# Mixture of experts: rows sorted into blocks of one expert, behind the attention of all sequences

**Profiler page.** The page is one execution under the profiler, slowest core; times in us unless marked ns, Lnnn a source line. Parts: engine busy times, 40 slices in busy tenths (PEclk is TensorE's granted clock), DMA queues, the critical chain, the costliest instruction groups (busy, mean ns, idle before and its releaser), DMA issues. The chain is left out here.

```text
span 2886.5 us, 60625 instructions
## 1 busy us (share of the span) xinstructions
PE 2716.6 (94%) x20768; PEld 2444.7 (85%) x20768; DVE 2249.9 (78%) x5404; ACT 1422.1 (49%) x3042; POOL 1502.9 (52%) x1272
## 2 busy tenths in 40 slices
PE   4999999999999999999999999669999998999989
PEld 3899989998999899989998998558888887888878
DVE  5777887788777877787778777568887887888876
ACT  2555555555555455545554554446364463635432
POOL 6555565556555555565556556425353352534432
PEclk8999999999999999999999999769999999999999
DMA  5100010001000100010000020332222222221222
GB/s 121 50 15 15 19 51 15 15 19 51 15 15 19 44 17 20 12 51 15 15 19 21 15 77 15 116 111 68 75 63 66 70 61 64 69 76 57 68 69 84
DMA packets 57107, 134.12 MB, mean 46 GB/s; under 512 B 7329, under 2 KB 22817, under 8 KB 56865
## 3 DMA queue, kind: packets, MB, share of 16 engines
q1 hardware_dynamic: 55328, 126.84, 13.6%
q0 software_dynamic: 1536, 4.20, 0.8%
HBM read 90.38 MB, written 14.94 MB: 36 GB/s over the span
## 5 line engine op out<-in xcount | busy, mean ns | idle before, releaser
L298 POOL TENSOR_TENSOR hid_lo<-hid,hid_hi 128x512 fp32r<-128x512 f32 x384 | 504.0, 1320 | 64.8 <-ACT hid_hi L390 61.0
L385 ACT ACTIVATE hid<-ps_hid,b 128x512 f32<-128x512 f32 x384 | 264.5, 689 | 446.8 <-PE ps_hid L36 410.3
L1133 POOL TENSOR_TENSOR e_act_lo<-e_act_f,e_act_hi 128x512 fp32r<-128x512 f32 x144 | 187.7, 1304 | 535.2 <-ACT e_act_hi L1184 531.9
L34 PE MATMUL ps_hid<-w_hi,hid_lo 128*128 128x256 f32 x1536 | 444.1, 289 | 3.6 <-POOL hid_lo L298 3.6
L36 PE MATMUL ps_hid<-w_hi,hid_hi 128*128 128x256 f32 x1536 | 436.4, 284 | 0.0
L35 PE MATMUL ps_hid<-w_lo,hid_hi 128*128 128x256 f32 x1536 | 436.3, 284 | 0.0
L320 POOL TENSOR_TENSOR rs<-ve,minus_half 128x1 f32<-128x1 f32 x192 | 131.6, 686 | 523.8 <-DVE ve L587 523.8
L34 PE MATMUL ps_hid<-h1T_hi,w_lo 128*128 128x512 f32 x768 | 309.8, 403 | 11.6 <-issue 8.7
L35 PE MATMUL ps_hid<-h1T_lo,w_hi 128*128 128x512 f32 x768 | 305.6, 398 | 0.0
L34 PEld LDWEIGHTS ps_hid<-w_hi,hid_lo 128*128 128x128 f32 x1536 | 296.9, 193 | 5.9 <-POOL hid_lo L298 4.1
L36 PE MATMUL ps_hid<-h1T_hi,w_hi 128*128 128x512 f32 x768 | 301.4, 392 | 0.0
(11 more groups left out here) (221 smaller groups left out, 7983.4 us busy)
## 6 DMA issues: line engine op xcount, KB each, us to landing
e_w_lo<-lower SPq DMA_DIRECT2D x144, 384.0 KB, 3.0
hraw<-state SPq DMA_DIRECT2D x48, 512.0 KB, 2.9
w_raw<-in_w SPq DMA_DIRECT2D x12, 1024.0 KB, 10.3
w_raw<-in_moe SPq DMA_DIRECT2D x18, 384.0 KB, 3.8
lower<-e_w_lo SPq DMA_DIRECT2D x18, 384.0 KB, 2.6
out<-e_acc SPq DMA_DIRECT2D x8, 512.0 KB, 4.2
hidden<-state SPq DMA_DIRECT2D x7, 512.0 KB, 3.5
x_tok<-hidden SPq DMA_DIRECT2D x7, 512.0 KB, 4.8
```

Of the source, the lines that this page charges most:

```text
L34: pe.matmul(out, a[1], b[0], start=first, stop=False)
L298: pool.tensor_tensor(hid_lo[:, f, :], hid[f % 2][:, :], hid_hi[:, f, :].bitcast(F32), ALU.subtract).then_inc(hid_lo_ready, 1)
L385: act.activation(hid[f % 2][:, :], ps_hid[f % 2][:, :], ACT.Relu, bias=b1[:, f:f + 1]).then_inc(hid_ready, 1)
L1133: pool.tensor_tensor(lo[:, :], act_f[:, :], hi[:, :].bitcast(F32), ALU.subtract).then_inc(act_lo, 1)
```

**Timings so far.**

| what | value |
|---|---|
| median of three runs | 2877.2 us |
| the profiled execution, its own time and its span | 2888.68 us, 2886.5 us |
| granted TensorE clock, mean of the span | 0.973 of full |
| busy: PE, DVE, ACT, POOL | 2716.6, 2249.9, 1422.1, 1502.9 us |
| last store of an encoder result to `hidden` issued at | 1822.7 us |
| stores of `out`: first and last issued at | 2057.0 and 2883.1 us |
| chip-queue DMA (q1) | 126.84 MB at 13.6% of 16 engines |
| DMA issued by GpSimd with row indices (q0) | 4.20 MB at 0.8% of 16 engines |

**Reference program.**

```python
h = encoder(x)                      # 6 layers, 8 sequences of 512 tokens, D = 256
h = h + attention(_layernorm(h))    # 16 heads of 16, keys within 32 of the query
x = _layernorm(h).reshape(-1, 256)  # 4096 tokens
scores = sigmoid(x @ w_gate.T)      # 16 experts in 4 groups
...                                 # the 2 best groups, in them the 4 best experts: idx
w = take(scores, idx); w = w / (w.sum(-1) + 1e-6)
combine = (one_hot(idx, 16) * w[..., None]).sum(1)
g, u = silu(einsum('th,efh->tef', x, w1_e)), einsum('th,efh->tef', x, w3_e)   # F = 128
routed = einsum('tef,ehf,te->th', g * u, w2_e, combine)
return h + routed + swiglu(x, w1_s, w3_s, w2_s)   # shared: as two more experts of F = 128
```

**Modification.** The first encoder layers also write zeros to two buffers of 80 blocks of 128 rows in memory. Attention and gate of all eight sequences run first, 64 units of (128 queries, 8 heads) one behind another without a loop; the low parts of the experts' weights stay in SBUF. The sums of the softmax come from matmuls with ones and divide the output after the product with the values; before, ScalarE summed, and GpSimd divided the probabilities. For each half of the tokens (2048, a set) VectorE works out a row for each of a token's four choices, so that every block of 128 rows holds one expert's tokens only, and GpSimd scatters the normalized tokens to these rows (64 indirect DMAs of 128 rows a set). Then 80 steps of two blocks each turn, multiply and store, the expert read from a register; GpSimd gathers the four result rows of a token, and VectorE weights and adds them. 32 steps for the shared experts come last.

```diff
-SLOTS = SHARED + EXPERTS
-GATE_OPS = 25
-GATE_PARTS = 6, 15, 17, 19, GATE_OPS
+SETS, SEQS = 2, 4
+TILES = SEQS * TT
+BLOCKS = 80
+PAIRS = SETS * BLOCKS // 2
+GATE_PARTS = 6, 15, 20, 24, 34
+ROUTE_PARTS = 6, 25, 48
...
+            def divide(w, n):
+                dve.wait_ge(oT_ps, 8 * w + n + 1)
+                wait(dve, oT_lo, 8 * w + n - 1)
+                dve.reciprocal(inv[:, :], ps_sum).then_inc(inv_ready, 1)
+                dve.wait_ge(inv_ready, 8 * w + n + 1)
+                dve.tensor_tensor(oT_f[n % 2][:, :], ps_o, inv[:, :], ALU.mult).then_inc(oT_ready, 1)
...
+            def send(n):
+                w, i, j = n // (TT * TOP), n // TOP % TT, n % TOP
+                if n == 0:
+                    pool.wait_ge(rows_ready, 1)
+                if i == 0 and j == 0:
+                    pool.wait_ge(to_go_in[w % 2], 16 * (w // 2 + 1))
+                scatter(pool, sorted_x[0], route, 0, TT * w + i, j, to_go[w % 2][:, i, :]).then_inc(gone[w % 2], 16)
...
+            for slot in range(FIRST_SLOT, LAST_SLOT + 1):
+                if unit(slot):
+                    score(*unit(slot))
...
+                if unit(slot - 2):
+                    turn_probs(*unit(slot - 2))
...
+                if unit(slot - 3):
+                    mix(*unit(slot - 3))
...
+def routed(nc, ins, both, route, signals, sorted_x, sorted_z, y_dram, h_dram, out):
...
+            for t in range(SETS * TILES):
...
+                for j in range(TOP):
+                    pool.indirect_dma_start(
+                        out=back[t % 3][:, j, :], out_offset=None, in_=sorted_z[t // TILES],
+                        in_offset=bass.IndirectOffsetOnAxis(ap=route.row[:, t // TILES, t % TILES, j:j + 1],
+                                                            axis=0)).then_inc(back_in[t % 3], 16)
...
+            def load_experts(b):
+                _, values = nc.values_load_multi_w_load_instructions(
+                    route.expert[0:1, b:b + 4], engines=[mybir.EngineType.PE], min_val=0, max_val=EXPERTS - 1)
...
+            def up(q):
...
+                for i in range(2):
+                    sl = slice(i * P, (i + 1) * P)
+                    for k in range(KD):
+                        m = passes(pe, ps_h[q % 2][:, i, :, :].rearrange("p w f -> p (w f)"), (hi[:, k, sl], lo[:, k, sl]),
+                                   weights(q, i, slice(k * D, (k + 1) * D)), k == 0, k == KD - 1)
...
+            load_experts(0)
+            for q in range(-1, STEPS + 2):
+                if q >= 0 and q % 2 == 0 and 2 * q + 4 < SETS * BLOCKS:
+                    load_experts(2 * q + 4)
+                if q + 1 < STEPS and not shared_of(q + 1):
+                    turn_rows(rows_of(q + 1))
+                if 0 <= q < STEPS:
+                    up(q)
+                if 0 <= q - 1 < STEPS:
+                    turn_act(q - 1)
+                if 0 <= q - 2 < STEPS:
+                    down(q - 2)
```

More of the change, by code:

```diff
@@ L57, in __init__, with load_expert, encoder @@
         self.gate_raw = flat[:, 0:KD * EXPERTS]
-        self.expert_raw = [flat[:, 512:1280], flat[:, 1280:2048],
-                           self.w2_raw[:, 0:3, :].rearrange("p k d -> p (k d)")]
-def encoder(nc, ins, both, state, hidden):
+        self.expert_raw = [flat[:, 512:1280], flat[:, 1280:2048]]
+def load_expert(sp, ins, e, raw, done):
+    for which in range(2):
+        sp.dma_start(raw[:, 0:2 * D].rearrange("p (k w f) -> p w k f", k=KD, w=2)[:, which, :, :],
+                     ins["moe"][:, e, which * D:which * D + D].rearrange("p (k f) -> p k f", k=KD)).then_inc(done, 16)
+    sp.dma_start(raw[:, 2 * D:3 * D], ins["moe"][:, e, 2 * D:3 * D]).then_inc(done, 16)
+def encoder(nc, ins, both, state, hidden, sorted_x):
     ctx = ExitStack()
@@ L216, in _, with clear_x, loads @@
             bias1(0)
-            def loads(t0):
+            def clear_x(g, n):
+                sp.dma_start(sorted_x[g][bass.ds(n, 1), :, :, :].rearrange("n p a d -> p (n a) d"),
+                             both.zeros[:, :].unsqueeze(1).broadcast_to([P, CLEAR, D])).then_inc(x_cleared, 16)
+            def loads(t0, clear=None):
                 load_h(t0 + 8, 0, 3)
@@ L233, in _ @@
                 weights(l)
-                loads(t0)
+                loads(t0, 2 * l - 2)
                 load_h(t0 + 28, 1, 0)
@@ L876, with __init__ @@
 PAIR = 2 * HD
-GATE_OPS = 25
-GATE_PARTS = 6, 15, 17, 19, GATE_OPS
-APART = 12
+SETS, SEQS = 2, 4
+TILES = SEQS * TT
+BLOCKS = 80
+PAIRS = SETS * BLOCKS // 2
+CLEAR = 8
+LATE = 11
+GATE_PARTS = 6, 15, 20, 24, 34
+GATE_OPS = GATE_PARTS[-1]
+ROUTE_PARTS = 6, 25, 48
+ROUTE_OPS = ROUTE_PARTS[-1]
+FIRST_SLOT, ROUTE_SLOT, SCATTER_SLOT = -5, 8 * SEQS + 13, 8 * SEQS + 17
+LAST_SLOT = 8 * SEQS * (SETS - 1) + ROUTE_SLOT + 3
 def window(b):
     return min(max(QB * b - HALF, 0), T - WIN)
-def experts(nc, ins, both, hidden, out):
-    lower = nc.dram_tensor("lower", [SLOTS, P, 3 * D], F32)
+class Route:
+    def __init__(self, nc, ctx):
+        self.w_hi = ctx.enter_context(nc.sbuf_tensor("r_w_hi", [P, EXPERTS, 3 * D], F32R))
+        self.w_lo = ctx.enter_context(nc.sbuf_tensor("r_w_lo", [P, EXPERTS, 3 * D], F32R))
+        self.row = ctx.enter_context(nc.sbuf_tensor("r_row", [P, SETS, TILES, TOP], U32))
+        self.weight = ctx.enter_context(nc.sbuf_tensor("r_weight", [P, SETS, TILES, TOP], F32))
+        self.expert = ctx.enter_context(nc.sbuf_tensor("r_expert", [P, SETS * BLOCKS], I32))
@@ L898, in experts, with scatter, attention @@
+def scatter(pool, rows, route, g, t, j, src):
+    return pool.indirect_dma_start(out=rows, out_offset=bass.IndirectOffsetOnAxis(ap=route.row[:, g, t, j:j + 1],
+                                                                                 axis=0), in_=src, in_offset=None)
+def attention(nc, ins, both, route, outer, hidden, sorted_x, y_dram, h_dram):
     ctx = ExitStack()
@@ L949, in experts @@
[L949 to L969, removed]
@@ L970, in experts @@
-        lo_stored, lo_in = [sem(f"lo_stored{i}") for i in range(3)], [sem(f"lo_in{i}") for i in range(3)]
+        g_rank, g_sum = sb("g_rank", [P, TT, GROUPS]), sb("g_sum", [P, TT])
+        taken, share = sb("taken", [P, TILES, EXPERTS]), sb("share", [P, TILES, EXPERTS])
+        earlier = sb("earlier", [P, TILES + 1, EXPERTS])
+        count = sb("count", [P, EXPERTS], F32R)
+        steps_i, blocks_i = sb("steps_i", [P, TILES], I32), sb("blocks_i", [P, BLOCKS], I32)
+        steps, blocks = sb("steps", [P, TILES]), sb("blocks", [P, BLOCKS])
@@ new lines, in attention @@
+        table, row_of = sb("table", [P, 16, 16]), sb("row_of", [P, TILES, EXPERTS])
+        below_i = table[:, 0:8, :].rearrange("p a b -> p (a b)").bitcast(I32)
+        n_blocks, first, end, base = (sb(n, [P, EXPERTS]) for n in ("n_blocks", "first", "end", "base"))
+        best, expert_f = sb("best", [P, TILES, 8]), sb("expert_f", [P, BLOCKS])
+        ps_s = ctx.enter_context(nc.psum_tensor("a_ps_s", [P, HC, P], F32))
+        ps_p = ctx.enter_context(nc.psum_tensor("a_ps_p", [P, HC, P], F32))
@@ new lines, in attention @@
+        ps_wo, ps_yT = ps_c[:, 0:D], ps_c[:, :].rearrange("p (k t) -> p k t", k=KD)
+        ps_gate = ps_c[:, 0:2 * EXPERTS].rearrange("p (i e) -> p i e", i=2)
+        ps_below, ps_all = ps_c[:, 0:EXPERTS], ps_c[:, EXPERTS:2 * EXPERTS]
+        consts_in, attn_in, raw_in = sem("consts_in"), both.attn_in, both.raw_in
+        x_in = [both.x_in, sem("x_in1"), sem("x_in2")]
+        y_stored, h_stored = sem("y_stored"), sem("h_stored")
+        to_go_in, gone = [sem(f"to_go_in{b}") for b in range(2)], [sem(f"gone{b}") for b in range(2)]
@@ L989, in experts, with gate_begin, active, unit @@
         yT_ps, yT_hi, yT_lo = sem("yT_ps"), sem("yT_hi"), sem("yT_lo")
[L990 to L996, removed]
+        gate_ps, gate_exp, step_done = sem("gate_ps"), sem("gate_exp"), sem("step_done")
+        count_ready, count_ps, rows_ready = sem("count_ready"), sem("count_ps"), sem("rows_ready")
+        signals = Signals(nc, outer)
         def wait(eng, sm, value):
-            if not isinstance(value, int) or value > 0:
+            if value > 0:
                 eng.wait_ge(sm, value)
[L1003 to L1026, removed]
+        def gate_begin(w):
+            return GATE_OPS * w + ROUTE_OPS * (w // SEQS)
+        def active(slot):
+            return [(w, slot - 8 * w) for w in range(BATCH) if -9 <= slot - 8 * w <= 20]
+        def unit(n):
+            return (n // UNITS, n % UNITS) if 0 <= n < UNITS * BATCH else None
         block = ctx.enter_context(nc.Block())
@@ L1054, in store_out @@
[L1054 to L1063, removed]
-                    load_raw(e + 3)
-                if e == 3:
-                    sp.wait_ge(hb_ready, 1)
-                    sp.wait_ge(xT_ps, 2)
-                    load_x(1)
@@ L1083, in _ @@
-            store_out(BATCH - 2)
-            for e in range(3, SLOTS):
-                load_low(BATCH - 1, e)
-            store_out(BATCH - 1)
```

(257 more changed lines are left out.)

862 lines of the change are left out of this document (445 added, 417 removed).

**After the run.** The kernel now needs 3.4% less time.

The kernel takes 2782.1 us with the change (median of four runs, 2776.5 to 2785.9) against 2878.0 us before (2877.1 to 2879.1): a ratio of 0.9655, 95% interval 0.9643 to 0.9667, 96 us less. The profiled execution after took 2776.54 us, a span of 2774.6 us, 112 us under the span before; the profiled execution before was some 10 us slower than its median, the one after 5.5 us faster, so the traces show a little more than the medians.

The account below looks back on a forecast made before the run. TensorE was taken to bound the kernel before behind the encoder; with the change, 55, 460, 45, 25, 370 and 15 us sum to 970, 87 us less than 1057. Forecast: 2790 us, between 2670 and 2920.

Parts of the forecast that it names:

- From the encoder's end to the first unit of the attention: Stretch behind the encoder, from 1830 us until the first attention unit: forecast at 55 us.
- Attention at 7.2 us per unit: Attention run alone: bounded by VectorE (masking, maxima, division, statistics, values, gate), 7.2 us with stalls, 460 us for 64 units.
- Draining, routing and loads: Between attention and expert steps: 45 us of draining and routing, 25 us of loads and low parts between the blocks.
- 112 steps at 3.3 us: Expert steps of two blocks: 2.2 us matmuls, perhaps 0.7 transposes, 0.4 reading the expert into registers; 370 us.
- Last gathers: End of the kernel, after the expert steps: last gathers forecast at 15 us.
- The sum: Everything behind the encoder: 970 us forecast with the change, 87 us less than the 1057 us before.
- The strongest way to the other side: Both new stages: clock 0.67, 8.5 us per attention unit; routed DMAs 460 us; end about 2960 us; slower overall 0.26.
- TensorE bounds the old order: Kernel before, behind the encoder: TensorE the bound, 124 of 130 us busy, VectorE 107; some 630 us of experts.

**Why the prediction was right.**

The forecast was 2790 us, faster; measured were 2782 us. The main cause: sorting the tokens by expert leaves 160 blocks of 128 rows, and 64 for the shared experts, in place of the 576 pairs of a token tile (128 tokens) and an expert that the old order computed, and the stage that computes them runs at TensorE's own pace. With each sorted block computed twice the kernel took 3000.4 us, 218 us more for 80 steps of two blocks, and away from the scatters and gathers TensorE was busy for 100 of 100 us. A pair of blocks costs 2.78 us; what did not double, waits and the reading of the experts, adds 0.38 us. The nearness of 8 us is partly luck, since errors of up to 36 us in the terms offset each other.

What this bought, and what it cost, by the traces. The old experts without attention beside them took 83.0 us for the last sequence; eight times that, an estimate, is 664 us. The new ones take 363 us to the end (2411.7 to 2774.6 us), 301 us less. Between the first masking (1845.8 us before, 1848.6 us after) and the end, everything else, attention, gate and routing, was worth 1040.7 - 664 = 377 us as long as it overlapped with experts; now it takes 563 us alone (1848.6 to 2411.7 us), 186 us more. The difference, 115 us, is that of the two traces from that point on; the medians show 96.

Point by point:

- *From the encoder's end to the first unit of the attention, 55 us.* Too much by 36 us: the first masking comes at 1848.6 us, 18.6 us after the 1830 us at which I let the encoder end. The kernel before had begun at 1845.8 us, so its trace could have shown it.
- *Attention at 7.2 us per unit, 460 us, bounded by VectorE.* The mechanism held in part, the size was 30 us short: 489.7 us, 7.65 us per unit. VectorE is busy for 6.43 us of it, 1.25 us of that for the division (I said 1.3). What I under-sized was the stall, 0.5 us in my sum and 1.2 us in the trace. Replacing the reciprocal by a copy took 37.5 us of work from VectorE and 17.5 us from the stage, 26 us from the median; taking 11 us of matmuls from TensorE moved the stage by 1 us. So VectorE's work sets the pace for a part, with its wait for the scores close behind (52.6 us in the stage, 71.3 us with the copy). What makes the scores late was not taken apart. The trace points beyond VectorE: TensorE's transposes of the probabilities, which share one fixed order with the scores, stood idle for 33.2 us in this stage until ScalarE had copied the previous ones.
- *Draining, routing and loads, 70 us.* 73 us. These are the last sequence's normalization, gate and row numbers, and then the first loads, for which TensorE waits 18.7 us at one place.
- *112 steps at 3.3 us, 370 us.* 353 us. The matmuls and transposes of a step, 2.9 us in the sum, measured 2.78 us. The 0.4 us for reading the expert into registers was too much: where nothing else waits, the steps of the changed kernel take 2.83 and 3.08 us in turn, and the longer one holds the reading of four experts, about 0.13 us a step. The rest of the 0.38 us is other waits, among them 10.8 us for loaded rows over the 80 steps, which the sum did not have; that all of it together comes near 0.4 us is luck.
- *Last gathers, 15 us.* 10 us.
- *The sum.* 970 us forecast for what follows 1830 us, 945 us in the trace. The start, too long by 36 us, and the steps, too long by 17 us, outweigh the attention, too short by 30 us.
- *The strongest way to the other side: attention alone at a granted clock of 0.67, and indexed DMAs at 180 GB/s.* Its parts stayed out. The granted clock in the attention was 0.89. And the indexed DMAs do not run at 180 GB/s: that figure came from the embedding's 32 gathers alone, 4.20 MB in 0.8% of the engines' time (the rounding allows 171 to 194 GB/s); after the change the same queue moved 37.77 MB in 4.6%, 296 GB/s. Why the embedding's gathers came out lower was not looked into. All queues together reached 334 GB/s over 50 us. The Trainium skill, "DMA: Bandwidth & Descriptors", section "Specifications", gives about 358 GB/s as memory's limit for a core; over the 30 us from 2455 us the profile counts 369 GB/s, a rough count since it puts the engines' share at 1.03, so this trace does not bear it out as a cap. Leaving out three quarters of the scatters beside the first steps changed nothing that can be measured (2779.2 us).
- *TensorE bounds the old order.* This step failed, without harm: the sum took the old stage's length from the trace. I read TensorE's 124 busy of 130 us as the bound of the old order, and 630 us of experts as TensorE time to be had. In the old order, 235 us of matmuls left out gave back only 39 us: per sequence 124.5 us became 121.2 us, and TensorE then waited for VectorE's additions (72.8 us over five sequences before its weight loads, 19.5 us with all matmuls in place). Half of each routed expert's tokens left out, on all engines, gave back 122 to 128 us, about half of the matmul time left out (256 us by estimate). The change takes work for the experts off VectorE as well: additions and activations fell from 434 to 167 us of busy time, with 112 us of new splitting into high and low parts. That this, and a stage without attention in its order, let the change collect its saving is argued from these numbers; no run separates the two.

**What to carry to other kernels.**

An engine that is busy for 95% of a stretch need not be worth 95% of it: where two engines exchange signals slot by slot and the second is busy for 83%, taking work from the first alone may return a sixth of what was taken. To price a change that breaks up an overlap, cost each new stage by its own slowest engine, add what lies between the stages, and set against that what the old stage cost with its partner and without. Computing the disputed unit of work twice prices it in place, waits apart from work; but only what is doubled is priced, and here the reading of the experts was not.

**What the runs showed of the hardware.**

VectorE's reciprocal of 128x128 from PSUM took 0.954 us, and the copy that replaced it 0.289 us. The Trainium skill, "VectorE: DVE Perf Modes", section "First, the fixed hardware budget", says that the reciprocal is an iterative division with a repeat count of 8, while an addition needs one of the pipe's eight slices. The rows agree in that the reciprocal takes 3.3 times as long as the copy; the repeat count itself no run shows.

Small operations of the gate took up to twelve times their usual time while GpSimd worked on SBUF. In the timeline of the changed kernel, VectorE's adding of one to 64 numbers, 0.20 us elsewhere (at 2371.46 us), starts just behind GpSimd's addition of the output bias and ends with it; then the reading of two operands stretches beside GpSimd's masking of the queries (0.21 us at 2372.27 us):

```profile
1957.35 2.36 DVE L1434 TENSOR_SCALAR a_g_e<-a_g_e 128x64 f32<-128x64 f32 x1
...
1960.34 0.90 DVE L1437 TENSOR_TENSOR a_g_two<-a_g_s 128x48 f32<-128x48 f32 x1
```

```profile
1957.28 2.38 POOL L1152 TENSOR_TENSOR a_x<-a_x,a_bo 128x1024 f32<-128x1024 f32 x1
...
1960.14 1.04 POOL L1160 TENSOR_TENSOR a_qm<-a_qf,a_hmask 128x512 f32<-128x512 f32 x1
```

The Trainium skill, "SBUF — State Buffer", section "SBUF: two separate sides", states that VectorE and GpSimd share one pair of ports, that an instruction of VectorE takes the pair in a two-port mode or with two inputs from SBUF, that the pair is an exclusive lock, and that the loser waits for the whole instruction. These rows agree in that both instructions of VectorE end 0.05 and 0.06 us after GpSimd's; which mode they ran in no run shows. The line that adds one lost most: it took 1.55 us on average over the eight sequences, for 0.20 us undisturbed, about 11 us in all.
